# A two-layer hypergraph convolution: the second batch's degrees and B stage ahead of the first D stage, products of zeros ahead of the first A stage, and six F stages with 512-column products

**Profiler page.** The page is one execution under the profiler, slowest core; times in us unless marked ns, Lnnn a source line. Parts: engine busy times, 40 slices in busy tenths (PEclk is TensorE's granted clock), DMA queues, the critical chain, the costliest instruction groups (busy, mean ns, idle before and its releaser), DMA issues.

```text
span 637.4 us, 11994 instructions
## 1 busy us (share of the span) xinstructions
PE 620.3 (97%) x4808; PEld 467.7 (73%) x4808; DVE 473.3 (74%) x1148; ACT 290.9 (46%) x540; POOL 111.6 (18%) x132
## 2 busy tenths in 40 slices
PE   2999899999999999999999999999999999999998
PEld 2756758688586885778766886768858688586887
DVE  6999878976599665995779948798478876388632
ACT  4476743463435535364353632646334363125620
POOL 0115029230310304004040040401212012000000
PEclk9999989999999999999999999999999999999999
DMA  8995870069800697109940099203990159000701
GB/s 336 260 348 105 143 320 4 31 144 179 339 34 1 160 201 301 34 1 204 258 201 34 26 222 299 116 34 84 205 364 10 34 111 213 9 1 2 197 3 67
DMA packets 146215, 89.78 MB, mean 141 GB/s; under 512 B 134896, under 2 KB 135536, under 8 KB 141168
## 3 DMA queue, kind: packets, MB, share of 16 engines
q1 hardware_dynamic: 146160, 89.02, 51.8%
HBM read 47.06 MB, written 8.39 MB: 87 GB/s over the span
## 4 chain that ended last, share of the span: by engine, by line
PE 90%; DVE 6%; ACT 2%; DMA 1%; issue 0%
PE acc L583 18%; PE acc L600 18%; PE acc L523 15%; PE acc L564 12%; PE acc L544 11%; PE acc L503 7%; PE acc L505 7%; PE acc L485 2%; DVE z L940 1%; DMA z<-z_split_ring 1%; DVE incidence L876 1%; DVE stat L945 1%; DMA x_in<-x 1%; ACT z L673 1%; ACT z_split_ring L672 1%; ACT residual L649 1%
## 5 line engine op out<-in xcount | busy, mean ns | idle before, releaser
L583 PE MATMUL acc<-xw_split,incidence 128*128 128x256 f16 x1024 | 113.2, 273 | 0.0
L600 PE MATMUL acc<-edge_means,incidence_t 128*128 128x256 f16 x1024 | 113.1, 273 | 0.0
L583 PEld LDWEIGHTS acc<-xw_split,incidence 128*128 128x128 bf16 x1024 | 100.1, 98 | 13.2 <-DVE xw_split L976 0.2
L600 PEld LDWEIGHTS acc<-edge_means,incidence_t 128*128 128x128 bf16 x1024 | 100.2, 98 | 13.1
L630 ACT ACTIVATE edge_means<-acc,edge_inverse 128x256 f16<-128x256 f32 x128 | 55.4, 474 | 116.8 <-PE acc L583 69.9
L503 PE MATMUL acc<-h_split,incidence 128*128 128x257 f16 x448 | 98.6, 273 | 0.0
L505 PE MATMUL acc<-h_split,incidence 128*128 128x256 f16 x448 | 98.6, 273 | 0.0
L523 PE MATMUL acc<-incidence_t,edge_means 128*128 128x512 bf16 x448 | 97.8, 379 | 0.0
L564 PE MATMUL acc<-w_split,z 128*128 128x256 f16 x768 | 87.2, 276 | 2.2 <-DMA z<-z_split_ring 2.2
L564 PEld LDWEIGHTS acc<-w_split,z 128*128 128x128 f16 x768 | 75.8, 99 | 12.3 <-issue 2.5
L544 PE MATMUL acc<-w_split,pt_split 128*128 128x512 f16 x384 | 84.2, 379 | 0.0
(11 more groups left out here) (104 smaller groups left out, 636.9 us busy)
## 6 DMA issues: line engine op xcount, KB each, us to landing
adj_in<-adj SPq DMA_DIRECT2D x32, 1024.0 KB, 10.4
out<-residual SPq DMA_DIRECT2D x32, 256.0 KB, 2.6
x_in<-x SPq DMA_DIRECT2D x7, 1024.0 KB, 5.5
edge_weights<-adj SPq DMA_DIRECT2D x7, 512.0 KB, 3.7
x_in<-x SPq DMA_DIRECT2D x2, 512.0 KB, 4.5
z<-w1t SPq DMA_DIRECT2D x1, 512.0 KB, 12.5
xw_split<-w2t SPq DMA_DIRECT2D x1, 512.0 KB, 13.3
incidence_t<-incidence SPq DMA_TRANSPOSE x32, 4.9
```

The lines of the kernel that those rows point to most:

```text
L583: last = nc.tensor.matmul(acc[:, 0:DOUT], inc[:, b.slot, ct, P * et:P * (et + 1)], xw[:, ct, part, :], start=(ct == 0 and part == HI), sto ...
L600: last = nc.tensor.matmul(acc[:, 0:DOUT], inc_t[:, b.slot, ct, et, :], edge[:, et, part, :], start=(et == 0 and part == HI), stop=(et == T ...
```

**Timings so far.**

| what | us |
|---|---|
| three runs | 640.55, 637.48, 637.70 |
| median | 637.7 |
| the profiled execution's own time | 639.25 |
| its span, from the first to the last instruction | 637.4 |
| TensorE busy in the span | 620.3 |
| VectorE, ScalarE, GpSimd busy | 473.3, 290.9, 111.6 |

**Task.**

```python
h = jnp.maximum(_layernorm(x, axis=-1), 0.0)
x = x + _L0_gnn_ref(h, adj, W1, b1, gamma, beta, W2, b2)
...
def hypergraph_conv(x, adj, W, b):
    H = (adj != 0).astype(x.dtype)
    w = adj.reshape(N, -1)[:, :C]            # the first row of adj
    xw = jnp.einsum('ncd,hd->nch', x, W)
    Dn = jnp.einsum('nce,ne->nc', H, w)
    Dn = jnp.where(Dn > 0, 1.0 / Dn, 0.0)
    Be = H.sum(axis=1)
    Be = jnp.where(Be > 0, 1.0 / Be, 0.0)
    m = Be[:, :, None] * jnp.einsum('nce,nch->neh', H, xw)
    out = Dn[:, :, None] * jnp.einsum('nce,neh->nch', H, m)
    return out + b
...
h = jax.nn.relu(hypergraph_conv(x, adj, W1, b1))     # 256 -> 512
h = layer_norm(h, gamma, beta)
y = hypergraph_conv(h, adj, W2, b2)                  # 512 -> 256
return y + x
```

**Patch.** It has four parts. (1) GpSimd sets the first `edge` tile to zero, and TensorE issues 22 products of 512 zero columns into bank 7 as soon as the first half of x is there, ahead of A(0). (2) The order of the work on the weights' scales changes: the largest W2 value and `split_weights` come behind the first batch's drained A tiles, and the W1 factor behind the second batch's statistics of x. (3) In the first round of the loop TensorE runs the second batch's degrees (products of three columns, as the first batch's) and B(1) ahead of D(0), with a new order of E(0) behind it. The drains of A(1) move ahead of most splits of z, the statistics of the third batch's x in among those splits, and its load by SP ahead of the second transpose of z. The second batch's degree passes on VectorE and its load of edge weights go. (4) In F(0) to F(5) one product of 512 columns takes the place of two of 256: the high and the low part go to two halves of a bank, and VectorE adds them to the residual in two steps, the second of which waits for the first.

```diff
+    PAIRED = N - 2
+    BUSY = 22
...
             for q in range(QUARTERS):
+                if q == 1:
+                    load_x(Batch(0, 2))
                 sp.wait_ge(zs_ready, QT * (q + 1))
                 transpose_z(b0, q)
-            load_x(Batch(0, 2))
...
+            nc.gpsimd.memset(edge[:, 0, :, :], 0.0).then_inc(zeros_set, 1)
...
+            def keep_busy():
+
+                pe.wait_ge(zeros_set, 1)
+                pe.wait_ge(x_first, 16)
+                for _ in range(BUSY):
+                    nc.tensor.matmul(acc_ring[:, RING - 1, :], edge[:, 0, HI, 0:P],
+                                     edge[:, 0, :, :], start=True, stop=True)
...
-                    if not (isinstance(b.loop, int) and b.offset == 0):
+                    if b.offset > 1:
                         pe.wait_ge(xf_ready, b.next(-1).count(T, j + 1))
+                    if b.offset == 1 and place("B", b, j) == DEGREE_BANK:
+                        pe.wait_ge(deg_read, 2)
...
+                    elif b.offset == 0 and t >= T // 2:
+                        pe.wait_ge(pt_ready, b.next(1).count(4, t + 1 - T // 2))
                     else:
-                        pe.wait_ge(t1_ready, b.next(1).count(T, t + 1))
+                        pe.wait_ge(t1_ready, b.next(1).count(T, T if b.offset == 0 else t + 1))
...
+            def first_stage_e():
+
+                b = Batch(0, 0)
+                order = [(et, ct) for et in (0, 1) for ct in range(T - 1)] + [(0, T - 1), (1, T - 1)]
+                order += [(et, ct) for et in range(2, T) for ct in range(T)]
+                for et, ct in order:
+                    if ct == 0:
+                        pe.wait_ge(xf_ready, b.count(T, et + 1))
+                    if et == 0:
+                        pe.wait_ge(xw_ready, b.count(T, ct + 1))
...
+                        if b.offset < PAIRED:
+                            last = nc.tensor.matmul(acc[:, :], inc_t[:, b.slot, ct, et, :], edge[:, et, :, :],
+                                                    start=(et == 0), stop=(et == T - 1))
+                            continue
...
+            keep_busy()
             first_stage_a()
...
+                if n == 0:
+                    first_degrees(Batch(0, 1))
+                    stage_b(Batch(0, 1))
+                    stage_d(Batch(0, 0))
+                    first_stage_e()
...
+            root_x(b1_)
+            drain_b(b0, 0)
+            drain_b(b0, 1)
             act.wait_ge(w1_scale, 5)
             copy(w1s[:, :, HI, :], w1f, scale=wr[:, 2:3])
             copy(w1f, w1f, scale=wr[:, 2:3]).then_inc(w_hi, 1)
-            root_x(b1_)
-            drain_b(b0, 0)
-            drain_b(b0, 1)
...
+                    acc = bank("F", b, ct)
+                    if b.offset < PAIRED:
+                        V.scalar_tensor_tensor(out=res[:, b.slot, ct, :], in0=acc[:, DOUT:2 * DOUT],
+                                               scalar=dn2[:, b.slot, ct:ct + 1], in1=res[:, b.slot, ct, :],
+                                               op0=ALU.mult, op1=ALU.add).then_inc(out_half, 1)
+                        dve.wait_ge(out_half, b.count(T, ct + 1))
+                    V.scalar_tensor_tensor(out=res[:, b.slot, ct, :], in0=acc[:, 0:DOUT],
```

More of the change, by code:

```diff
@@ L168, in place @@
             elif stage == "D":
-                at = 3 * T + 4 + PER_BATCH * k - (T if last else 0)
+                at = 4 * T if first else 3 * T + 4 + PER_BATCH * k - (T if last else 0)
             elif stage == "E":
@@ L457, in bias_times_w2, with first_degrees @@
                 last.then_inc(bias_done, 1)
-            def first_degrees():
-                pe.wait_ge(col_step, 5)
+            def first_degrees(b):
+                if b.offset == 0:
+                    pe.wait_ge(col_step, 5)
+                else:
+                    pe.wait_ge(t1_ready, b.count(T, DEGREE_BANK - place("A", b, 0) + 1))
+                    for q in range(QUARTERS):
+                        pe.wait_ge(inc_t_ready[q], b.count(16, 16))
                 for ct in range(T):
@@ L586, in stage_e @@
                     last.then_inc(e_done, 1)
+            def first_stage_e():
[7 more added lines that the diff above has]
+                        pe.wait_ge(xw_ready, b.count(T, ct + 1))
+                    acc = bank("E", b, et)
+                    for part in (HI, LO):
+                        last = nc.tensor.matmul(acc[:, 0:DOUT], inc[:, b.slot, ct, P * et:P * (et + 1)],
+                                                xw[:, ct, part, :],
+                                                start=(ct == 0 and part == HI), stop=(ct == T - 1 and part == LO))
+                    if ct == T - 1:
+                        last.then_inc(e_done, 1)
             def stage_f(b):
@@ L691, in phase_b @@
                 drain_b(b, 1)
-                if bx is not None:
+                if b.offset == 1:
+                    h0_hi_part(bx, 1)
+                elif bx is not None:
                     h0_hi_part(bx, 1)
@@ L697, in phase_b, with upper_h0 @@
                 drain_b(b, 2)
-                if bx is not None:
+                if bx is not None and b.offset > 1:
                     h0_hi_part(bx, 3)
                 drain_b(b, 3)
+            def upper_h0(bx):
+                h0_tiles(bx, 2)
+                h0_tiles(bx, 3)
+                h0_hi_part(bx, 2)
+                h0_hi_part(bx, 3)
             def z_relu_tile(b, t):
@@ L791, in _ @@
             z_relu_tile(b0, 7)
+            for et in range(T // 2):
+                t1_hi_part(b1_, et)
             z_split(b0, 2)
@@ L931, in phase_b @@
                         incidence(bi, 3)
-                    h0_lo(bx, 2)
+                    if b.offset > 1:
+                        h0_lo(bx, 2)
                 b_lo(b, 2)
-                if bx is not None:
+                if bx is not None and b.offset > 1:
                     h0_lo(bx, 3)
@@ L1102, in _ @@
                     t1_lo_part(b0, et)
-            factor(0, w1_scale, 1.0 / (H0_SCALE * PT_SCALE * W_SCALE))
+            dve.wait_ge(gamma_w2, 1)
+            largest(1, gf).then_inc(max_here, 1)
+            split_weights()
             x_stats(nxt)
             inverse_root(x_ln, x_step, nxt, X_STEPS, 1.0)
+            factor(0, w1_scale, 1.0 / (H0_SCALE * PT_SCALE * W_SCALE))
             b_lo(b0, 0)
@@ L1117, in _ @@
             h0_lo(nxt, 0)
[L1118 to L1122 removed]
+            degrees_from_bank(b0)
             node_inverse(b0)
@@ L1151, in _ @@
             z_lo(b0, 0)
+            edge_inverse(nxt, 0)
             z_stats(b0, 7)
+            for et in range(T // 2):
+                t1_lo_part(nxt, et)
+            variance(z_ln, z_stat, z_step, b0, Z_STEPS, DH, upper)
             z_lo(b0, 1)
-            variance(z_ln, z_stat, z_step, b0, Z_STEPS, DH, upper)
-            z_lo(b0, 2)
-            edge_inverse(nxt, 0)
             inverse_root(z_ln, z_step, b0, Z_STEPS, ZN_SCALE, upper)
-            z_lo(b0, 3)
-            t1_lo_part(nxt, 0)
-            t1_lo_part(nxt, 1)
             dve.wait_ge(w2_scale, 5)
```

90 lines of the change are left out of this document (51 added, 39 removed).

**After the run.** Run time went down by 0.59%.

The changed kernel takes 634.35 us (median of 6 runs, 634.15 to 635.42), the kernel before 637.7 in the same comparison: ratio 0.9941, 95% interval 0.9921 to 0.9960, 3.35 us faster. The profiled execution of the changed kernel took 634.97 us with a span of 633.2; against that of before (639.25, 637.4) this is 4.3 and 4.2 us less.

A forecast was written before the change was run, and what follows sets the result against it. TensorE, busy 97% of the span, was taken as the bound. Terms −1.5 + 1.6 − 4.4 + 0.2 − 1.0 = −5.1 us took the profiled 639.25 to 634.1; less 1.55 for the median, 632.6 us, range 630.8 to 636.5.

The forecast's parts named there:

- rival 1: Ahead of A(0): the zeros give nothing, as the clock doesn't rise or falls again; 634.1 us, chance 0.13.
- rival 2: D(0)'s wait moves to B(1), D(0) or E(0) instead of going; say 635.3 us, chance 0.17.
- D(0): First D stage, now behind degrees and B(1): its wait for z and its stretch at 1.2 GHz go, −4.4 us.
- rival 4: F stages: a 512-column product takes the slot of one of 256; 591 us, chance 0.01.
- The zeros: Ahead of A(0): products of zeros raise the clock, so A(0) runs at full rate and B(0) starts earlier, −1.5 us.
- Order on the weight side: W1 and W2 scale work: first C drain 1.45 us later, TensorE not held up in C(0) or A(1), 0 us.
- Degrees: Second batch's degrees as 64 three-column products on TensorE, on the path: +1.6 us.
- B(1): B(1), now ahead of D(0), waits for the drained A(1) tiles: +0.2 us, bounds 0 and 1.6.
- pairs: F(0) to F(5): one 512-column product for two of 256 saves 0.16 us per stage, −1.0 us.
- the second drain: VectorE's extra drain per F tile: 0.52 us more each, with 1.0 us of cover left, so 0 us.
- Rival 3: VectorE becomes the bound in F, from 0.86 us per extra drain; about 652 us, or 639 without clock falls, chance 0.08.

The follow-up runs named there:

- the lower group: Runs of the unchanged kernel before that took 636.8 to 638.4 us: 48 of its 82 runs.
- the third execution: The kernel before, unchanged, profiled for a third time: 637.56 us.
- the third drain: The changed kernel with a third dependent VectorE pass per tile in the six paired F stages, adding zero times the sum: 655.34 us.
- the upper group: Runs of the unchanged kernel before that took 639.3 us or more: 34 of its 82 runs.
- the filled gap: The kernel before with nine more products of 512 columns in D(0), ahead of its wait for the last transposes of z: 641.09 us, ratio 1.0038.

**Why the prediction held, and where it was off.**

634.35 lies in the range (630.8 to 636.5) and 1.75 above the value. It lies outside the 631.3 to 634 that the prediction gave to its own forecast, and the range reached to it only for the rivals, above all 1 and 2, which did not happen. So the range held in part by luck: one term was too large, and another, too small, took back a part of it.

- **The step that failed** is the last one, "The median of the runs shown, 637.7, lies 1.55 below that execution, so I predict 632.6". A sum made against one execution was carried to the median as if the execution were slower for reasons that the change doesn't touch. It was slower because of a thing that the change removes: the fall of the clock in D(0), which a run of the lower group doesn't have. Against its own execution the sum was nearly right: −5.1 forecast, −4.2 in the spans of the two executions (B(0) came only 0.7 us earlier there, for the 22 zeros ended late), −5.0 with the execution of 15 zeros (632.4).
- **D(0)**, −4.4: right for the execution (14.87 to 10.49), mis-sized for the median: in the one profiled execution of the lower group it is −1.65. (The prediction set B(1)'s start at 83.91, where the last product of D(0) ends; its first product starts at 83.75. So D(0) took 14.71 us and the term was −4.2. A(3)'s start, 212.66, is read in the same way; its first product starts at 212.50. And rival 4's sum gives 592, not 591.)
- **The zeros**, −1.5: the mechanism was right, the size wrong. It stood on one rise of the clock, 3 us after the first product. In the other traces that start without zeros the rise comes up to 5.7 us after it, and over all of them B(0) starts between 27.50 and 28.77; in the changed kernel with zeros it starts between 25.93 and 26.80. For a run of the lower group (B(0) at 28.30, the third execution) it is −2.4. The same spread makes 22 zeros end late in some runs.
- Against the third execution the terms are −2.4 (zeros) + 1.6 (degrees) − 1.65 (D(0)) + 0.1 (B(1)) − 1.0 (pairs) = −3.35 us; the spans, 635.7 and 632.4 with 15 zeros, differ by 3.3.
- **Order on the weight side**, 0: right in the result, for a reason that the prediction left out. It walked VectorE and ScalarE and took GpSimd for free. The all-reduce moved from 25.76 to 31.14, and behind it GpSimd started nothing for 10.2 to 11.8 us in four traces. VectorE's first C drain came at 48.66, 2.4 us later than before, where 1.45 was forecast with 2.9 as bound. With zeros, the low part of W1 was ready at 42.28, 1.6 us ahead of C(0) at 43.91, and in the run with unpaired F at 43.91, just in time; without them, and with the reduction behind the drains, C(0) waited 0.6 to 1.4. That the gain passes to B(0) because the reduction stands behind the drains fits the trace of the zeros on the kernel before, where the reduction held B(0).
- **Degrees** (+1.6), **B(1)** (+0.2), **pairs** (−1.0) and **the second drain** (0.52, cover of 0.67 left where 1.0 was forecast, both to the end of F's window; 0.51 to A(3)'s first product): right. Rival 3 is real and close, as the third drain shows.
- Rivals 1, 2 and 4 did not happen.

Open: why before's clock falls in D(0) in some runs only, what makes ten runs of the upper group long without a fall, and why z lands late at the last D in the kernel before with zeros alone (2.0 us, and 1.4 with the filled gap, 1.0 with the degrees on VectorE).

**What to carry to other kernels.**

A sum is made against one execution; before it is moved to a median, ask which of its terms differ from run to run, and look at a second and third execution for them. Where a step is moved, follow what it starts on every engine, the idle-looking ones too: a reduction on VectorE set when GpSimd could work 12 us later. An engine that has half a microsecond of cover left in a repeated stage pays for any larger lateness again and again: six waits, 16.1 us, in the run with the third drain.

**What the runs showed of the hardware.**

- After the all-reduce GpSimd can take 10 to 12 us until it starts its next instruction, though its inputs are there. The trace without zeros shows a configuration step at once behind it and nothing until 45.21:

```profile
L415 POOLq MODIFY_POOL_CONFIG  x2: 83/83/83, 33.4 to 33.4; - x2
```

  From that step to the start it is 11.8 us, 10.2 to 11.8 in the four traces in which GpSimd waited for nothing else, and at most 8.6 in the changed kernel's, where it began as ScalarE let it. The Trainium skill ("GPSIMD Engine Reference", section "Instruction dispatch") has a load without a row of its own behind this step, for the first call of a freshly loaded kernel, and gives about 6 us. Here the time behind the step is up to twice that, while DMA moves some 370 GB/s; that it is the same load isn't shown, and whether the traffic lengthens it wasn't tried.
- TensorE's clock, by spacing, went from the lower to the full level 2.9 to 5.7 us after the first product over fourteen traces, for zeros (2.9 to 5.4) as for data (3.2 to 5.7). In the start-up it stayed at full level through a pause of 1.9 us without products.
